# Decoder layer on eight cores: table load first, x tiles 0 and 1 ahead of the weights, q and k turned in two banks, own room for a load

## What was changed

ScalarE runs one square root on a constant first, and the exponential for lambda moves one step ahead. x tile 1 is loaded ahead of the weights; tiles 0 to 2 are measured and normalised ahead of part of the weight splits; tile 2 is turned ahead of the projections of v; the two halves of v's weights are centred ahead of their splits. q's turn goes to bank 6 and k's to bank 7, both ahead of the step's projections. The loads of chunk 1's first head get room of their own (`qk_more`) and are issued in slot 23. Some slots of tile and context steps move by one to four, and `NORM_LAG` goes from 3 to 4.

```diff
-CONTEXT_AT = (7, 11, 15, 19, 23, 27, 32, 36)
+CONTEXT_AT = (8, 10, 14, 18, 22, 28, 30, 36)
+FIRST_LOAD = 23
 WHEN = [
-    (38, 40, 43, 46, 48, 52, 55, 57, 60, 63, 67, 68),
-    (47, 49, 52, 55, 57, 61, 64, 66, 69, 72, 76, 77),
-    (56, 59, 61, 64, 66, 70, 73, 75, 78, 81, 86, 87),
+    (38, 40, 43, 46, 48, 52, 55, 57, 60, 63, 67, 72),
+    (47, 49, 52, 56, 57, 61, 63, 65, 68, 71, 75, 77),
+    (56, 59, 61, 64, 66, 70, 73, 75, 77, 81, 90, 91),
...
-    (101, 103, 105, 106, 107, 109, 112, 114, 117, 120, 125, 127),
-    (102, 104, 106, 107, 108, 110, 113, 116, 119, 122, 130, 134),
-    (103, 105, 107, 108, 109, 111, 114, 118, 120, 122, 130, 136),
+    (101, 103, 105, 106, 107, 109, 112, 114, 117, 121, 126, 127),
+    (102, 104, 106, 107, 108, 110, 113, 116, 119, 122, 129, 138),
+    (103, 105, 107, 108, 109, 111, 114, 118, 120, 122, 130, 138),
 ]
-NORM_LAG, TOP_LAG, ROUND_LAG, CLIP_LAG = 3, 3, 5, 4
+NORM_LAG, TOP_LAG, ROUND_LAG, CLIP_LAG = 4, 3, 5, 4
...
+        qk_more = a.take([2 * 3 * CHUNK], F16)
-            slot, blocks = ((p + 2) % 3, 2) if p < HEADS else ((p + 1) % 2, 3)
+            slot, blocks = ((p + 2) % 3, 2) if p < HEADS else (p % 2, 3)
...
-            return 6 if t < TWO_BANKS else ((6, 0) if t < ATTENDING else (0, 1))[n]
+            return ((6, 7) if t < ATTENDING else (0, 1))[n]
... SyncE
             load_x(0)
+            load_x(1)
             load_matrix(0)
-            load_x(1)
...
-                if j == 1 and HEADS <= p + 1 < PAIRS:
+                if n == FIRST_LOAD:
+                    load_qk(HEADS)
+                if j == 1 and HEADS < p + 1 < PAIRS:
                     load_qk(p + 1)
... TensorE
             for t in range(2):
                 turn_tile(t)
+            for t in range(2):
                 project(t, 0)
             for t in range(2):
                 project(t, 1)
+            turn_tile(2)
             for t in range(2):
                 project_v(t)
             for s in range(FIRST, PROJECT_STEPS):
-                if 2 <= s - TURN < TILES:
+                if 3 <= s - TURN < TILES:
                     turn_tile(s - TURN)
+                if 0 <= s - OUT:
+                    turn_qk(s - OUT, 0)
+                    turn_qk(s - OUT, 1)
                 if 2 <= s - QKV_LAG < TILES:
                     for n in range(2):
                         project(s - QKV_LAG, n)
-                if 0 <= s - OUT:
-                    turn_qk(s - OUT, 0)
-                if TWO_BANKS <= s - OUT:
-                    turn_qk(s - OUT, 1)
                 if 2 <= s - QKV_LAG < TILES:
                     project_v(s - QKV_LAG)
-                if 0 <= s - OUT < TWO_BANKS:
-                    turn_qk(s - OUT, 1)
-                if s == TILES + 2:
+                if s == TILES + 3:
                     turn_context_max()
... ScalarE
+            act.activation(rms[:, 0:1], rms_eps[:, :], ACT.Sqrt)
             normalise_tile(0)
             hi_half(0)
             hi_tile(0)
+            normalise_tile(1)
             hi_half(1)
-            normalise_tile(1)
-            hi_half(2)
             hi_tile(1)
-            for m in range(3, QKV):
+            for m in range(2, QKV - 1):
                 hi_half(m)
+            normalise_tile(2)
+            hi_half(QKV - 1)
... VectorE
             measure_tile(0)
+            measure_tile(1)
             lo_half(0)
             lo_tile(0)
             lo_half(1)
-            measure_tile(1)
+            lo_tile(1)
             lo_half(2)
-            lo_tile(1)
             lo_half(3)
+            centre_half(0)
+            measure_tile(2)
+            centre_half(1)
             for h in range(2):
-                centre_half(h)
                 lo_half(2 * VALUES + h)
```

More of the change, by code:

```diff
@@ L212, in qk_part @@
         def qk_part(p):
-            slot, blocks = ((p + 2) % 3, 2) if p < HEADS else ((p + 1) % 2, 3)
+            slot, blocks = ((p + 2) % 3, 2) if p < HEADS else (p % 2, 3)
             words = blocks * 2 * CHUNK
-            return slot, qk_sb[:, slot * words:(slot + 1) * words].rearrange("p (i m t) -> p i m t", i=blocks, m=2)
+            part_ = qk_more if p >= HEADS and slot == 0 else qk_sb[:, 0:words] if p >= HEADS else qk_sb[:, slot * words:(slot + 1) * words]
+            return slot, part_.rearrange("p (i m t) -> p i m t", i=blocks, m=2)
         def qk_loads(p):
@@ L386, in decoder_layer @@
         PROJECT_STEPS = TILES + OUT
-        TWO_BANKS = TILES + TURN - OUT
         ATTENDING = TILES - 2
@@ L472, in load_qk @@
                     sp.wait_ge(w_lo, QKV)
-                reached(sp, scored, 2 * keys_before(p - 2 if c == 0 else p - 1) if p >= 3 else 0)
+                reached(sp, scored, 2 * keys_before(p - 2 if c == 0 else p - 1) if p >= 3 and p != HEADS else 0)
                 rows_ = slice(h % 2 * 2 * HD, (h % 2 + 1) * 2 * HD)
@@ L586, in turn_qk @@
                     pe.wait_ge(qkT_lo, before[-1])
+                elif qkT_bank(t, n) == 7:
+                    pe.wait_ge(v_copied, 2)
                 elif qkT_bank(t, n) == 0:
@@ L598, in turn_context_max @@
                 pe.wait_ge(ctx_max_ready, 1)
-                pe.wait_ge(v_copied, 2)
+                pe.wait_ge(qkT_lo, 2 * ATTENDING)
                 pe.transpose(w_ps[:, 0:P], ctx_max[:, :].broadcast_to([P, P]), ident[:, :]).then_inc(ctx_turned, 1)
@@ L972, in _ @@
                     root(s - RMS)
+                if s == TILES - 1 + RMS:
+                    act.wait_ge(lam_chain, 4)
+                    act.activation(lam_exp[:, :], lam_sum[:, :], ACT.Exp).then_inc(lam_chain, 1)
                 if 2 <= s - TURN < TILES:
@@ L976, in _ @@
                     hi_qk(s - OUT, 0)
-                if 2 <= s < TILES:
+                if 3 <= s < TILES:
                     normalise_tile(s)
@@ L980, in _ @@
                     hi_qk(s - OUT, 1)
-                if s == TILES + RMS:
-                    act.wait_ge(lam_chain, 4)
-                    act.activation(lam_exp[:, :], lam_sum[:, :], ACT.Exp).then_inc(lam_chain, 1)
                 for n in slots_after(s):
@@ L1361, in _ @@
                     sine_part(s - ROPE)
-                if s < TILES:
-                    measure_tile(s)
+                if s + 1 < TILES:
+                    measure_tile(s + 1)
                 if 0 <= s - RMS < TILES:
@@ L1517, in _ @@
             make_constants()
-            for t in range(2):
+            for t in range(3):
                 factors_tile(t)
@@ L1522, in _ @@
                     cosine_part(s - ROPE)
-                if s < TILES:
-                    factors_tile(s)
+                if s + 1 < TILES:
+                    factors_tile(s + 1)
                 if 0 <= s - ROPE < TILES:
```

## The program it belongs to

```python
x = x + attn(_layernorm(x))        # the stage in which the change acts
x = x + xattn(_layernorm(x), ctx)  # softmax over 1024 context rows, W1, relu, W2, layer norms
x = x + ffn(_layernorm(x))         # rows and columns quantised to int8, product, rescaled
# attn:
q = (x @ Wq.T).reshape(B, T, 2 * H, hd); k = ...; v = (x @ Wv.T).reshape(B, T, H, 2 * hd)
q = apply_rotary(rmsnorm(q), cos, sin);  k = apply_rotary(rmsnorm(k), cos, sin)
attn = softmax(causal(q @ k.T / sqrt(hd)))
attn = attn[:, :, 0] - lam * attn[:, :, 1]
out = layernorm(attn @ v) * (1.0 - LAMBDA_INIT)   # per head
return out @ Wproj.T
```

## Baseline

| what | value |
|---|---|
| median of 3 runs | 471.03 us (470.96 to 471.62) |
| profiled execution | 474.54 us, span of its slowest core 472.7 us |
| spans of the eight cores | 464.8 to 472.7 us |
| granted TensorE clock, by core | 0.947 to 0.961 |
| TensorE busy (matmul) | 409.8 us, 87% of the span |
| VectorE, ScalarE, GpSimd busy | 294.1, 188.4, 139.6 us |
| TensorE busy from 0 to 38 us | 21.2 us |
| TensorE busy from 38 to 85 us | 47.0 us |
| TensorE busy from 85 to 100, and from 145 to 160 us | 10.7 and 8.9 us of 15 |

### Profiler output for the unedited kernel

How to read it: one execution, slowest core, us unless ns; L and a number is a source line. 1 busy time by engine, 2 the same in 40 slices (tenths; PEclk the granted TensorE clock), 3 DMA queues, 4 the chain that set the end, 5 groups by cost and what they waited for, 6 DMA issues and landing times.

```text
span 472.7 us, 6312 instructions; the slowest of 8 cores (464.8 to 472.7 us)
## 1 busy us (share of the span) xinstructions
PE 409.8 (87%) x2177; PEld 188.9 (40%) x2177; DVE 294.1 (62%) x570; ACT 188.4 (40%) x368; POOL 139.6 (30%) x189
## 2 busy tenths in 40 slices
PE   1868999969788699999799999999987979999924
PEld 0333555534344133434334434443333544555401
DVE  3669688763766257674546655638574644576894
ACT  3343344457555355532542533434552032112223
POOL 2016557551244233132022032113121411131254
PEclk9997999979999799999899999999997999999966
DMA  8607523379965644223002002020102000000002
GB/s 226 196 22 198 143 74 61 103 131 223 134 150 96 136 112 145 67 90 88 25 0 69 0 24 67 1 78 13 44 3 89 0 1 0 1 1 1 0 0 89
DMA packets 33023, 34.29 MB, mean 73 GB/s; under 512 B 5344, under 2 KB 23776, under 8 KB 32992
## 3 DMA queue, kind: packets, MB, share of 16 engines
q1 hardware_dynamic: 32992, 33.90, 29.4%
HBM read 27.59 MB, written 6.29 MB: 72 GB/s over the span
## 4 chain that ended last, share of the span: by engine, by line
PE 59%; DVE 13%; issue 7%; ACT 6%; SPq 5%; DMA 4%; POOL 4%; POOLq 0%; ACTq 0%
PE bank L698 10%; PE bank L725 9%; PE bank L741 9%; PE bank L657 9%; PE bank L566 6%; PE bank L639 4%; SPq L480 4%; PE bank L687 3%; PE bank L577 3%; POOL shared L1488 2%; ACT attend_sb L878 2%; PE bank L749 1%; DMA shared<-in_ctx 1%; DMA attend_sb<-qk_scratch 1%; POOL head_fac L1442 1%
## 5 line engine op out<-in xcount | busy, mean ns | idle before, releaser
L878 ACT ACTIVATE attend_sb<-bank 128x512 f32<-128x512 f32 (+1 forms) x192 | 83.5, 492 | 119.3 <-PE bank L641 61.9
L657 PE MATMUL bank<-attend_sb,v_all 128*64 128x512 f32 (+3 forms) x384 | 85.3, 526 | 0.0
L639 PE MATMUL bank<-attend_sb 128*128 128x512 f16 (+1 forms) x192 | 53.8, 342 | 10.6 <-DMA attend_sb<-qk_scratch 9.8
L566 PE MATMUL bank<-shared 128*128 128x512 f16 x192 | 47.8, 411 | 3.0 <-DVE shared L1056 3.0
L1452 POOL TENSOR_TENSOR small<-small,eps 128x1 f32<-128x1 f32 x32 | 6.9, 216 | 120.7 <-DVE small L1196 120.6
L1442 POOL TENSOR_TENSOR head_fac<-head_var,half 128x4 f32<-128x4 f32 x16 | 17.7, 1109 | 74.1 <-DVE head_var L1155 74.0
L639 PEld LDWEIGHTS bank<-attend_sb 128*128 128x128 f16 x192 | 18.2, 99 | 42.6 <-ACT attend_sb L878 21.1
L725 PE MATMUL bank<-shared 128*128 128x512 f16 x144 | 32.1, 379 | 0.2 <-DVE shared L1188 0.2
L741 PE MATMUL bank<-shared 128*128 128x512 f16 x144 | 32.1, 379 | 0.0
L566 PEld LDWEIGHTS bank<-shared 128*128 128x128 f16 x192 | 19.8, 104 | 28.1 <-issue 6.1
L657 PEld LDWEIGHTS bank<-attend_sb,v_all 128*64 128x64 f32 x384 | 19.6, 138 | 26.1 <-issue 21.3
(11 more groups left out here) (190 smaller groups left out, 715.5 us busy)
## 6 DMA issues: line engine op xcount, KB each, us to landing
attend_sb<-qk_scratch SPq DMA_DIRECT2D x160, 64.0 KB, 2.6
shared<-in_ctx SPq DMA_DIRECT2D x16, 256.0 KB, 6.6
qk_scratch<-shared SPq DMA_DIRECT2D x16, 256.0 KB, 4.7
shared<-in_x SPq DMA_DIRECT2D x14, 256.0 KB, 3.8
shared<-in_L_xattn_W_t SPq DMA_DIRECT2D x4, 512.0 KB, 4.8
out<-shared SPq DMA_DIRECT2D x6, 256.0 KB, 2.1
attend_sb<-in_L_attn_Wq_t SPq DMA_DIRECT2D x2, 512.0 KB, 5.6
attend_sb<-in_L_attn_Wk_t SPq DMA_DIRECT2D x2, 512.0 KB, 9.0
```

What stands on the lines that cost most here:

```text
L566: last = pe.matmul(dst, xnT[:, slot, a_, c], w_qkv[n][:, b_, c], start=(c == 0 and (a_, b_) == (0, 0)), stop=(c == KC - 1 and a_ == 1))
L639: last = pe.matmul(s_ps(n)[:, q0:CHUNK], key, qk[:, 0, m, q0:CHUNK], start=True, stop=not diagonal(p, j))
L657: last = pe.matmul(o_ps(p)[m * VD:(m + 1) * VD, q0:CHUNK], v_all[:, j, h * VD:(h + 1) * VD], probs_of(p, j, m), start=(j == 0), stop=(j == ...
L878: act.activation(probs_of(p, j, m), s_ps(n)[:, span(p, j):CHUNK], ACT.Exp, scale=MAP_SCALE).then_inc(expd, 1)
```

## On the chip

The edit saved 4.3% of the run time.

| what | before | after |
|---|---|---|
| median of all runs | 471.31 us (6 runs) | 460.61 us (6 runs) |
| runs compared | 470.96 to 473.4 us | 450.6, 451.69, 451.93 us |
| ratio of the runs compared | | 0.957 (95% interval 0.9548 to 0.9593) |
| profiled execution, span of its slowest core | 474.54, 472.7 us | 451.69, 449.9 us |

In three of the six runs after, cores of one die ran at a mean granted clock of 0.80 to 0.91 and took 466 to 512 us, and as this comes and goes whatever the kernel, such runs, and in single runs such cores, are left out of the ratio and of every other comparison here. By the ratio the kernel is 20.3 us faster. 455 us, with a range of 449.5 to 461 us, had been forecast.

The account below looks back on a forecast made before the run. TensorE was taken to bound the kernel wherever the change acts. Start 7.5 us, first scores 3.5 us and chunk 1 5 us summed to 16 us, giving 455 us, between 449.5 and 461 us.

Parts of the forecast that it names:

- a start worth 7.5 us: Before tile 3's turn: reordered measuring, turning and centring remove most of 7.0 us of TensorE waits; 7.5 us counted.
- first scores worth 3.5 us: Tile 3's k turn ahead of the projections: some 7 us earlier, removing a 4.30 us load wait; 3.5 us counted.
- chunk 1 worth 5 us: Chunk 1's first head: its load, 6.44 us on the chain, goes out nine slots ahead of use; 5 us.
- the moved slots taken as nothing: Moved tile steps: counted as no gain, with a microsecond or so of new waits on VectorE's queue inside the range.
- slow stretches could be won as well: Where the change acts, only TensorE's idle time or slow stretches can be won; no separate size given.
- the first projection would come up to a microsecond earlier: At the start: the first projection moves up by as much as a microsecond, included in the 7.5 us.
- The two table loads of 1.28 us: At the start: two table loads of 1.28 us lie in the same chains as the waits and are not added.
- the last tile's normalisation takes up part: At the first scores: the last tile's normalisation uses part of the vanished 4.30 us wait, leaving 3.5 us.
- a 6.44 us piece of the chain: Before chunk 1's first head: a load wait of 6.44 us on the chain, from which 5 us was forecast.
- The way to a slower kernel: q and k not rotated in time: TensorE waits about 3 us in six steps, 18 us, ending at 473 us; slower 0.03.

## Review

### Why the prediction was right, and which of its terms were not

The kernel became 20.3 us faster, from 471.3 to 451 us. The main cause is that TensorE, which bounds it up to the last score, stands still less in three places: until tile 2 is split at the start, ahead of tile 3's turn (3.84 us before, 0.6 to 1.5 us after), until the first heads' q and k are loaded back (2.5 to 4.9 us before by core, nothing after), and until the load of chunk 1's first head lands (1.85 to 5.25 us before, nothing after). Up to the last attention score the idle time of the median core fell from 36.1 to 20.8 us. The second part is the clock. Behind each of the three waits TensorE was granted the lower level (0.50 of full, 1.2 GHz) for 3.4 to 6.8 us in most cores; the sum of such stretches up to the last score fell from 20.5 to 3.4 us, and the busy time of the same matmuls from 310.9 to 302.5 us. Behind the last score some of it is lost again: 2.0 us of idle and 1.2 us of busy time more. Over the whole span that leaves 13.6 us of idle and 7.0 us of busy time (the same 2177 matmuls, 409.0 us before and 402.0 us after).

The forecast, 455 us with 449.5 to 461 us as its range, was made of a start worth 7.5 us, first scores worth 3.5 us, and chunk 1 worth 5 us, with the moved slots taken as nothing. Direction, places and range held. The step that failed is that it said that slow stretches could be won as well, and then counted waits only. The traces, stretch by stretch (medians of the cores; the clock's part is half of the drop in busy time at the lower level, an estimate):

| stretch | forecast | idle time less | clock |
|---|---|---|---|
| start, to tile 2's projection | 7.5 us | 5.6 us | 0.4 us |
| on to the first score | 3.5 us | 3.6 us | 2.4 us |
| chunk 0's slots, to chunk 1's first score | 5 us | 3.8 us | 1.6 us |
| slots 32 to 51 | nothing | 0.0 us | 1.7 us |
| slots 52 to 59 | nothing | 2.4 us | 1.6 us |
| slots 60 to the last score | nothing | 0.2 us | 0.0 us |
| behind the last score | nothing | -2.0 us | -1.4 us |

The 16 us forecast for the first three stretches stand beside 13.0 us of idle time there. The kernel came out 4 us below the forecast: the clock and the slots, which were in no term, brought more than the two oversized terms and the tail took away. That the total lies so near is in part luck.

- The start, said to give 7.5 us. The new start alone in the kernel before moved tile 2's first projection up by 6.3 us, the first score by 9.1 us and the span of the median core by 7.9 us over all runs. The waits gave less than was counted, 5.6 us of idle time: the wait for the value weights (1.72 us) fell to 0.23 us and the one ahead of tile 3's turn from 3.84 to 1.51 us (0.6 us on some cores), but the wait ahead of the second tile's projection (1.42 us), and one of 1.63 us ahead of the first tile's, only changed their place: the second tile's turn now waits 3.31 us for the first tile's split. What made up for it is mostly the clock: before, the projection behind the 3.84 us wait took 7.89 us for 24 matmuls and in the changed start 5.34 us. That this is the clock and not the order of work was shown by filling that wait with 14 useless matmuls in the kernel before: what it waited for came no sooner (37.3 us, before 37.2 us), the projection took 5.34 us, and the whole kernel became 1.7 us faster (ratio 0.9963, 0.9944 to 0.9982). The Trainium skill, "TensorE: Matmul & The Clock Gate", section "HAM oscillation — how this bites in real kernels", describes this pattern, a wait for a transfer after which the next matmuls run cold. By that rule the waits cost more than their length, and this trace agrees, for waits on transfers and on other engines alike. The forecast also said that the first projection would come up to a microsecond earlier. The first turn did, by 1.3 us (7.0 against 8.3 us, medians); the first projection came 1.2 us later (12.25 against 11.02 us), since the second tile's turn now stands in front of it.
- The two table loads of 1.28 us, not added since they lie in the same chains. One now runs at 0.73 us, while the engine has nothing to do; the one behind the first tiles' squares is gone. What they are worth alone was not measured. The Trainium skill, "ScalarE: Activation LUTs", section "What ACT_TABLE_LOAD costs", has 1283 ns for the load, which this trace confirms, and about 1380 ns of drain with it, for 2.66 us a switch. Here the measurement decides otherwise: the load began 0.02 us after the activation before it had ended (33.32 us) and the next one began 0.02 us after the load, so a switch cost 1.3 us.
- The first scores, said to give 3.5 us: the k turn of tile 3 ahead of the projections lets the store and the loads start earlier. With the old order of turns put back in the changed kernel, the first score came 3.8 us later, behind a wait of 3.74 us for the load, and the median span rose by 2.3 us (3.9 us over all runs). The term was right in size, 3.6 us of idle time for 3.5, and the clock added 2.4 us. That the last tile's normalisation takes up part was right too: 1.0 to 1.1 us in the second slot.
- Chunk 1's load, said to give 5 us by a 6.44 us piece of the chain. That piece was read on the slowest core, where TensorE stood still for 5.25 us; on the others it was 1.85 to 3.27 us, 2.7 us in the median. With the load put back in its old room a wait of 1.2 to 3.0 us returned, the median span rose by 1.0 us (2.2 us over all runs) and the slowest core's by 3.1 us, and the kernel took 454.9 us, 3.4 us more than the changed one. So the term was too large: 3.4 us of time, which is that of the slowest core, and about 2 us for a median core, for 5 us. The size of a piece of the chain was taken for the engine's own wait.
- The moved slots, taken as nothing. With the old slots put back, the last score came 4.1 us later and the span of the median core rose by 1.2 us (3.1 us over all runs; the kernel took 453.15 us, 1.7 us more): they take away a 2.39 us wait at slot 56, with the lower clock behind it, and lose 2.9 us in the tail, where a turn waits 9.71 us for VectorE and waited 5.96 us before. The net is 1 to 3 us and not nothing; that it is small is two effects that nearly cancel, and neither was forecast.
- The way to a slower kernel, turns asked for before q and k are rotated, didn't happen. The stage from 38 to 85 us stayed full (46.7 of 47 us busy, on the slowest core); the rotated tile was ready when its turn was asked for.

What stays open: start, turns, room and slots cost 6.5, 3.9, 2.2 and 3.1 us when undone singly (medians of the cores over all runs), 15.6 us in all, and together they brought 19.1 us. Which of the parts bring more together than singly was not tried. Why a core gets the lower clock behind one wait, and its neighbour doesn't behind the same one, isn't told by the runs either.

### What to carry to other kernels

When TensorE bounds a kernel, look at the granted clock behind every wait of it before pricing the wait: here idle time was 13.6 us of the gain, and the shorter busy time of the same matmuls, nearly all of it clock, another 7.0 us. Read a wait on all the cores and not on the slowest alone, since one and the same transfer was waited for 1.85 us on one core and 5.25 us on another, and read the spans of several runs before setting parts against each other: in one profiled execution each, the slots were worth 1.2 us, over all runs 3.1 us. When steps are moved between slots, look at the tail separately: 4.1 us were won in the middle and 2.9 us lost at the end, where another engine's queue sets the pace.

### What the runs showed of the hardware that wasn't expected

- Useless matmuls in an idle stretch made the kernel faster: 14 of them (3.19 us) in a wait of 3.84 us saved 2.55 us of the next projection, and the kernel took 1.7 us less (ratio 0.9963, 0.9944 to 0.9982).
- Around the end of a wait of 2.39 us (ahead of the turn at slot 56, in the kernel before) the granted clock fell to 0.50 for 3.4 us in five of eight cores, and not at all in three. In the changed kernel it did so after one of 1.68 us, near 112 us, in four cores (0, 2, 3 and 5), about 1 us behind its end.
- With chunk 1's first load in its old room, eight cores waited 1.2 to 3.0 us for it. The lower clock came behind it in three of them, which had waited 2.6 to 2.7 us, and not in the one that had waited 3.0 us. The slowest core became 3.1 us slower where the median core lost 1.0 us.
